# A patch tile filled by four strided transfers in place of one

**Trace summary.** How to read it: one execution, slowest core, us unless ns; L and a number is a source line. 1 busy time by engine, 2 the same in 40 slices (tenths; PEclk the granted TensorE clock), 3 DMA queues, 4 the chain that set the end, 5 groups by cost and what they waited for, 6 DMA issues and landing times.

```text
span 2744.3 us, 165904 instructions
## 1 busy us (share of the span) xinstructions
PE 2597.1 (95%) x73582; PEld 1464.9 (53%) x73582; DVE 1915.2 (70%) x3518; ACT 1635.5 (60%) x2903; POOL 265.2 (10%) x188
## 2 busy tenths in 40 slices
PE   5989899999999999999999999999999799997959
PEld 3555465555555555555555555655555355543524
DVE  6667667766667676667676666767766776887874
ACT  3766567677777777777777777776767412120300
POOL 0100011200000000000000000001200041221020
PEclk9999999999999999999999999999999899999979
DMA  6999899988999999899999999987878120001304
GB/s 199 274 252 259 234 248 291 288 218 213 252 249 242 259 247 228 210 231 245 248 261 255 237 225 239 225 211 190 211 189 214 67 77 1 0 1 42 86 26 169
DMA packets 143765, 536.04 MB, mean 195 GB/s; under 512 B 16064, under 2 KB 16864, under 8 KB 142304
## 3 DMA queue, kind: packets, MB, share of 16 engines
q1 hardware_dynamic: 143712, 535.34, 74.6%
HBM read 467.50 MB, written 67.77 MB: 195 GB/s over the span
## 4 chain that ended last, share of the span: by engine, by line
PE 86%; DVE 7%; DMA 3%; issue 2%; ACT 1%; POOL 1%; SPq 1%; DVEq 0%; ACTq 0%
PE pc L1376 24%; PE pc L1361 20%; PE py L1404 12%; PE pn L1391 9%; PE pc L1471 8%; PE pw L1391 3%; PE pc L1554 3%; PE pc L1589 2%; DMA patch<-planes_d 2%; PE pn L1363 1%; PE pw L1363 1%; DMA X<-xt 1%; DVE X L1163 1%; DVE bst L852 1%; PE py L1471 1%
## 5 line engine op out<-in xcount | busy, mean ns | idle before, releaser
L1376 PE MATMUL pc<-patch,fwx 64*32 64x512 f16 x24576 | 789.9, 381 | 30.4 <-ACT pc L739 14.8
L965 DVE TENSOR_TENSOR sqr<-sqr,sqi 128x512 f32<-128x512 f32 x768 | 515.5, 702 | 416.8 <-ACT sqi L747 357.1
L1361 PE MATMUL pc<-patch,fwx 64*32 64x512 f16 x12288 | 728.2, 379 | 9.6 <-DMA patch<-planes_x 4.8
L1376 PEld LDWEIGHTS pc<-patch,fwx 64*32 64x32 f16 x24576 | 390.5, 92 | 330.5 <-issue 51.2
L973 DVE TENSOR_TENSOR mhl<-mag,mhl 128x512 f16<-128x512 f32 x768 | 534.9, 697 | 26.4
L1361 PEld LDWEIGHTS pc<-patch,fwx 64*32 64x32 f16 x12288 | 375.6, 91 | 308.9 <-issue 88.8
L756 ACT ACTIVATE mag<-sqr 128x512 f32<-128x512 f32 x768 | 484.0, 631 | 24.3 <-DVE sqr L965 23.9
L971 DVE CAST mhl<-mag 128x512 f16<-128x512 f32 x768 | 328.8, 428 | 193.9 <-ACT mag L756 190.9
L1391 PE MATMUL pw<-patch,fwx 64*32 64x512 f16 x6144 | 439.7, 383 | 2.0 <-issue 2.0
L1391 PE MATMUL pn<-patch,fwx 64*32 64x512 f16 x6144 | 440.2, 383 | 0.0
L739 ACT ACTIVATE pc<-pc 128x512 f32<-128x512 f32 x512 | 298.0, 582 | 233.2 <-PE pn L1363 185.0
(11 more groups left out here) (199 smaller groups left out, 2595.6 us busy)
## 6 DMA issues: line engine op xcount, KB each, us to landing
patch<-planes_d SPq DMA_DIRECT2D x512, 545.0 KB, 6.6
patch<-planes_x SPq DMA_DIRECT2D x256, 545.0 KB, 6.6
planes_d<-HL SPq DMA_DIRECT2D x12, 714.0 KB, 8.5
HL<-basis SPq DMA_DIRECT2D x32, 256.0 KB, 2.7
out<-X SPq DMA_DIRECT2D x32, 256.0 KB, 2.0
X<-xt SPq DMA_DIRECT2D x24, 256.0 KB, 11.3
wload<-ibasis SPq DMA_DIRECT2D x6, 1024.0 KB, 8.1
planes_d<-HL SPq DMA_DIRECT2D x16, 374.0 KB, 7.6
```

The lines of the kernel that those rows point to most:

```text
L965: nc.vector.tensor_tensor(sqr[:, i, :], sqr[:, i, :], sqi[:, i, :], ALU.add).then_inc(power_done, 1)
L1361: nc.tensor.matmul(quadrant(re_bank[ri], half, img), fwx[rows, wt, 4 + 2 * kt + ri, :], moving, start=first, stop=kt == wt == 1)
L1376: last = nc.tensor.matmul(quadrant(bank, half, img), fwx[64 * t:64 * t + 64, wt, 2 * kt + ri, :], window(buf, img, t, half, h, 4 * kt + (0 ...
```

**Starting point.**

| what | value |
|---|---|
| median of 3 runs | 2748.55 us |
| profiled execution, its own time | 2746.28 us |
| its span in the trace | 2744.3 us |
| TensorE busy | 2597.1 us (95%) |
| granted TensorE clock, mean | 0.981 |
| all transfers issued by SyncE, share of 16 DMA engines' span | 74.6% |
| even-tile transfers | 256, of 545.0 KB |
| difference-tile transfers | 512, of 545.0 KB |
| even and difference passes run | from 31.6 to 2135 us of the span |

**Computes.**

```python
xr = x.reshape(Bb * C, 1, Hh, Ww)
kern = filters.reshape(SO * 2, 1, K, K)
feat = jax.lax.conv_general_dilated(xr, kern, window_strides=(1, 1), padding=[(pad, pad), (pad, pad)], ...)
feat = feat.reshape(Bb, C, SO, 2, Hh, Ww)
mag = jnp.sqrt(feat[:, :, :, 0] ** 2 + feat[:, :, :, 1] ** 2)
...
y = jnp.einsum('oc,bchw->bohw', w1, mag) + b1[None, :, None, None]
```

**Patch.** Four transfers, one for each value of the partition modulo 4.

The even tile's partitions are 16 plane copies by 8 rows. Each new transfer takes two of the 8 rows (y and y+4) of all 16 copies, to the partitions y, y+4, y+8 and so on: 32 partitions and a quarter of the bytes. Each adds 16 to the same semaphore, so TensorE waits for 64 where it waited for 16. The transfers of the difference tiles stay as they are.

```diff
                 t = q * CQ + cp
                 sp.wait_ge(conv_done, t * MARKS + (b * NQ * CQ * MARKS + X_IM))
-                src = bass.AP(planes_x, cp * (2 * XPL * PLANE) + q * QRUN + (b * C * XPL * PLANE + LEAD),
-                              [[PLANE, 2 * XPL], [ROW, 8], [1, LOAD]])
-                sp.dma_start(patch[:, buf, 2, 0:LOAD], src).then_inc(x_in[buf], 16)
+                for y in range(4):
+                    src = bass.AP(planes_x, cp * (2 * XPL * PLANE) + q * QRUN + (b * C * XPL * PLANE + LEAD + y * ROW),
+                                  [[PLANE, 2 * XPL], [4 * ROW, 2], [1, LOAD]])
+                    sp.dma_start(patch[y:P:4, buf, 2, 0:LOAD], src).then_inc(x_in[buf], 16)
                 sp.wait_ge(conv_done, t * MARKS + (b * NQ * CQ * MARKS + C_ALL))
...
-                pe.wait_ge(x_in[buf], g * (16 * CQ // 2) + i * 16 + 16)
+                pe.wait_ge(x_in[buf], g * (64 * CQ // 2) + i * 64 + 64)
```

**Estimate beforehand.** TensorE was taken as the bound, busy 299.5 of 300 us from 1200 to 1500 us. With nothing added in steady stretches and at most a few us where first bodies and plane stores crowd the queue: 2750 us, range 2743 to 2782.

**Outcome.** About level: a run takes 0.28% less time than it did.

The changed kernel takes 2742.41 us (median of 20 runs, 2732.59 to 2751.0) against 2749.03 us (20 runs, 2740.49 to 2761.15). The ratio is 0.9972 with a 95% interval of 0.9961 to 0.9984: faster by 0.28%, some 7.7 us (4.4 to 10.7); the medians themselves lie 6.6 us apart. The profiled execution of the changed kernel, at 2732.59 us, was its fastest run, so the two profiles differ by more (13.7 us) than the kernels do.

What follows compares the result with a forecast made beforehand.

Steps and rivals of the forecast that it cites:

- A change of under half a per cent: Whole kernel: time within 0.5% of before, chance 0.70; faster by over 0.5% had 0.04.
- even a free even tile could give back no more than those 4.8 us: TensorE's waits for even tiles over the whole span, 4.8 us, cap the gain; over half a per cent has hardly a source.
- the change removes no bytes: Even tile's transfers: no bytes are removed, and three issues are added per body.
- The way to the other side: DMA engines: three more transfers per body cost each 0.15 us apiece, about 2778 us; slower by over 0.5% had 0.26.
- The four issues: SyncE's queue: four issues at 0.54 us take 2.16 us in place of 0.54, 1.62 us more, 256 times.
- the difference tiles still start on time: SyncE's queue: 3.48 us idle before the difference issues has room for the 1.62 us more.
- the steady stretches gain nothing: Steady stretches: TensorE sets the pace, busy 299.5 of 300 us from 1200 to 1500 us; nothing is added on the path.

**Why the prediction was wrong.**

The forecast was 2750 us with 2743 to 2782 as the range. Measured: 2742.41 us, 0.6 us under the range, a ratio of 0.9972 (0.9961 to 0.9984). A change of under half a per cent was rightly held the likeliest; that it would be a gain, and from where, was not foreseen.

**The main cause.** While the first image is computed, the DMA engines also move planes and the inputs of the three later images, and late transfers hold TensorE up; an even tile in four transfers takes less of the engines' time. Before, from 120 to 320 us, their share was 0.98 and TensorE was busy 183 of 200 us. The chain of waits there ran through late difference tiles (12 us each) and through later inputs (14.6 us each), which stop VectorE, then ScalarE, then TensorE. With the even tile in four transfers, the share from 320 to 600 us fell from 0.93 to 0.88, the difference tiles left the chain, and TensorE had done 491 more matmuls by 600 us, 14.1 us of work at 276 matmuls in 7.95 us; that covers the difference between the two profiles, about half of it idle time and half a higher clock (below).

What places the gain: from 600 to 1800 us TensorE stood idle for only 1.6 us before, and from 1800 to 2100 us for 10.0 us before and 10.5 us after, so these traces show no gain in the later images. With four transfers from the second image on alone, no gain showed (0.9994, 0.9980 to 1.0008), and with four in the first image alone the kernel was faster (0.9981, 0.9966 to 0.9996). That the engines' time counts, and not the even tile's own landing, is shown by splitting all three tiles in two transfers each: the DMA share in 1200 to 1500 us went to 0.82 (0.97 before), the later inputs landed after 7.5 us (11.3), and the kernel took 2722.14 us, some 25 us less and a ratio of 0.9902 (a part of it clock, 0.984 on the mean of its runs against 0.982).

**The step that failed first: "even a free even tile could give back no more than those 4.8 us".** The 4.8 us are TensorE's waits for even tiles over the whole span. The step read TensorE's waits by the name of the tile. A transfer that is late because of the even tile need not be the even tile, and whoever waits for it need not be TensorE. The named waits did not shrink (6.7 us for even tiles after), and yet the kernel gained some 7.7 us. The interval of that gain, 4.4 to 10.7 us, still touches the bound; the run with all three tiles in two does not. TensorE's waits for all three tiles were 10.8 us before and 5.0 us in that run,

```profile
PE pc L1364 <- DMA patch<-planes_x: 5.0, 2, 3.5
```

and the gain was some 25 us. The trace of before had one such path: in 120 to 320 us VectorE waited 21.8 us for later inputs,

```profile
DVE sqr L965 <- DMA X<-xt: 21.8, 3, 10.4
```

and TensorE's wait behind it is booked to ScalarE. With all tiles in two VectorE's wait is 14.9 us, and this path is shorter. For the even tile alone that is not shown: VectorE's wait is 18.7 us with four transfers but 22.1 us with two, which gained as much, and 20.5 us with four from the second image on, which left the first image as it was. What goes with the split in every run is the other path: long pieces of difference tiles stand in the chain between 110 and 320 us two or three times in the three kernels whose first image was as before, and once or not at all in the five with a split there. The high DMA share (0.98) with TensorE at 183 of 200 us was there to be read, but I took 1200 to 1500 us as the place where the change acts.

**The second: from "the change removes no bytes" I booked no saving of the DMA engines' time.** The bytes stayed, but the queue's share fell from 74.6% to 69.6% of 16 engines over the span.

**The way to the other side, 0.15 us on every engine for each further transfer, did not come.** With 768 more transfers, and 12,288 more packets under 512 B, the engines' share fell. The Trainium skill, "DMA: Bandwidth & Descriptors", section "Anatomy of one DMA — SWDGE (gpsimd) path", says of transfers issued from GpSimd that on trn2 the write of the semaphore is almost free. The transfers here are issued by SyncE, and no run prices that write alone; the lower share does not speak against it.

**What held.** The four issues cost somewhat more than was summed (2.16 us forecast, 2.44 to 2.91 us measured), the difference tiles still start on time, and the steady stretches gain nothing: TensorE is busy 299.46 of 300 us from 1200 to 1500 us in both kernels, although the DMA share there went from 0.97 to 0.89.

**A part of the profiles' difference is the clock.** A body late in the first image shows a granted clock of 0.87 before and 1.00 after, and takes 3.3 us longer before. Windows of before and of after:

```profile
343.30:356.00 12.70, 9.90 (x292) 8.61 (x300) 7.41 (x15) 6.02 (x12) 3.01 (x2) 0.87 0.64 172
```

```profile
333.70:343.10 9.40, 8.18 (x292) 6.56 (x300) 7.27 (x14) 5.93 (x12) 2.95 (x2) 1.00 0.82 232
```

Both did 292 matmuls, in 9.90 us of busy time before and 8.18 us after; the other 1.6 us are idle time. Over the first 600 us some 7 of the 14.1 us come from such drops and 6.8 us from less idle time. The timed gain is not the clock: its mean was 0.982 over the 20 runs of the changed kernel, and 0.982 over 23 runs of the kernel before taken beside the experiments. Two kernels that left the first image as it was (one transfer with rows further apart later on, and four transfers later on) had done 17,876 and 18,056 matmuls by 600 us, against 17,942 before. So one profile places this stretch within about 5 us (180 matmuls), and the sizes rest on the timed ratios.

**What stays open** is why a split transfer takes less of the engines' time. The slow pace of the issues is unlikely: two transfers did nearly as much as four (share 0.91 and 0.89). The bytes that rows share are unlikely too, though not ruled out: rows 1,904 bytes apart in place of 272, which share 2,456 of their 4,360 bytes in place of 4,088, left the share at 0.96. And it is not only which rows go together: with two transfers by columns the share also fell, to 0.93, and the kernel took 0.9965 of the time. What these splits have in common, more and smaller transfers for the same tile, is all that is shown. Which of the two paths, difference tiles or later inputs, gave how much of the 7.7 us is open as well.

**What to carry to other kernels.**

Look for the stretches where the share of the DMA engines is near 1 and TensorE is not busy throughout, and follow the chain of waits there, before asking which tile TensorE waits for: a tile that is never late itself can make others late. What a change of a transfer is worth is the engines' time that it frees in those stretches alone; in the steady stretches of this kernel eight hundredths of the DMA share were worth nothing. Where the issuing queue has idle time, as SyncE's has here (3.48 us between two loads in a body of 7.95), trying a large strided load in two parts costs little.

**What the runs showed of the hardware that was not expected.**

A 545 KB tile of 128 rows moved with less time of the DMA engines in two or four transfers than in one: from 1200 to 1500 us, with the even tile in one, two and four transfers, their share was 0.97, 0.91 and 0.89, and with all three tiles of a body in two it was 0.82. The Trainium skill, "DMA: Bandwidth & Descriptors", section "Rules for kernel authors", advises against two transfers to disjoint partition halves and for one of 128 partitions. Here, with two transfers to the even and the odd partitions, the kernel took 0.9968 (0.9950 to 0.9985) of its time with one, and for such halves the measurement decides; they are interleaved, and no run tried two contiguous ones.
